# Four-layer transformer on one core: score maxima read one bank at a time, the last MLPs held behind attention, GpSimd given two DVE jobs

### What does this kernel compute?

```python
# x: (2, 512, 128) f32, 16 heads of 8, feed-forward 512
def attention_layer(x):                      # layers 0, 1, 2
    h = layernorm(x) * (1 + scale1) + shift1
    q, k, v = h @ Wq + bq, h @ Wk + bk, h @ Wv + bv
    q, k = q * cos + rot(q) * sin, k * cos + rot(k) * sin     # layers 1 and 2 only
    x = x + gate1 * (softmax(q @ k.T * s) @ v @ Wo + bo)
    h = layernorm(x) * (1 + scale2) + shift2
    return x + gate2 * (gelu(h @ W1 + b1) @ W2 + b2)
def last_layer(x):                           # layer 3, no attention
    n = where(mask, layernorm(x) * (1 + scale) + shift, 0)
    x = x + gate * where(mask, gelu(n @ A1) @ A2 + gelu(n @ B1) @ B2, 0)
    n = layernorm(x) * (1 + scale_f) + shift_f
    return x + gate_f * (gelu_tanh(n @ F1 + f1) @ F2 + f2)
```

### What was edited?

MAX banks go from four (read in pairs) to three (read one by one), EXP banks from three to four. The first step of job (6, half 1) and of job (7, half 0) waits in the order until the 14th and the 15th pair of exponentials of the last attention. Job 7 gets `xhat`, `hT` and `hid` of its own, in tiles no longer used. GpSimd adds the two products of the rotation and normalises one of the two token tiles of each half job; it also zeroes the second batch's q_stack, which ScalarE did. TensorE's warming products at the start read a zeroed tile of their own, and some are put behind the first two steps. The order's model has other weights, among them a higher price for a score product that stands alone.

```diff
-MAX_BANKS = 4
-EXP_BANKS = 3
+MAX_BANKS = 3
+EXP_BANKS = 4
-FIRST_PRODUCTS = 14
-SECOND_BATCH = 6.0
-EARLY_ANGLES = 3
+FIRST_PRODUCTS = [16, 2, 4]
+SECOND_BATCH = 4.0
+EARLY_ANGLES = 2
-READER MAX 1.14 (a pair of banks); AHEAD DVE 1.7, POOL 0.4, SP 0.5
-SLACK = {"ROWS": -1.7, "DENSE": -0.35, "PV": 0.7, "ANG": 0.2, "EXP": 0.4, "MAX": 0.4, "NEAR": 0.15, "BESIDE": 0.5, "ALONE": -0.25, "CHANGE": 0.0}
+READER MAX 0.607 (one bank); AHEAD DVE 0.95, POOL 1.35, SP 0.85
+SLACK = {"ROWS": -1.15, "DENSE": -0.35, "PV": 0.8, "ANG": 0.1, "EXP": 0.1, "MAX": 0.8, "NEAR": 0.15, "BESIDE": 0.5, "ALONE": 0.45, "CHANGE": 0.15, "LAST": 0.4}
+HOLD = {"61": 14, "70": 15}
...
         if name == "OT":
-            return need(("OG", ...), *([("WO", k - 1, half_of(h), 0)] if k > NB else []))
+            held = HOLD.get(f"{k}{h}", 0)
+            return need(("OG", ...), *([("WO", k - 1, half_of(h), 0)] if k > NB else []),
+                        *([("EXP", 2 * CHAINS - 1, held - 1, 1)] if held else []))
...
+    def partner(item, start, others):   # true where a score product of the other half can start with this one
...
-            favour = SLACK["BESIDE"] if beside else -SLACK["ALONE"]
+            favour = SLACK["BESIDE"] if beside else 0.0 if partner(item, start, others) else -SLACK["ALONE"]
...
-        xhat = sb("xhat", [P, 2, T, D])
-        hT = sb("hT", [P, 2, S])
-        hid = sb("hid", [P, 4, S])
+        # job LAST (k = 7): xhat and hT in work, hid in rot1
+            return xhat_12[:, slot, t, :] if slot < 2 else work[:, slot - 2, t * P:(t + 1) * P]
+            return hT_12[:, slot, :] if slot < 2 else work[:, slot, :]
+            return hid_12[:, c, :] if k < LAST else rot1[:, c // 2, c % 2, :]
...
-                    zero(q_stack[:, 1]..., q_zero[1])                               # ScalarE
+                        pool.memset(q_stack[:, 1]..., 0.0).then_inc(q_zero[1], 1)   # GpSimd
...
-                    for t in tiles:
+                    for t in tiles[:1] if shared(item[1:]) else tiles:              # DVE; GpSimd does tiles[1]
                         dve.tensor_scalar(xhat(slot, t), x[:, b, t, :], mv[...], rstd[...], ALU.subtract, ALU.mult)
...
-                    dve.tensor_tensor(work[:, m, cols], work[:, 2 + m, cols], work[:, 4 + m, cols], ALU.add)
+                pool.tensor_tensor(work[:, m, cols], work[:, 2 + m, cols], work[:, 4 + m, cols], ALU.add)
...
-                    dve.tensor_reduce(mx[:, G % 2, t, two columns], max_ps[:, two banks, :], AX_X, ALU.max, negate=True)
+                    dve.tensor_reduce(mx[:, G % 2, t, one column], max_bank(n), AX_X, ALU.max, negate=True)
```

More of the change, by code:

```diff
@@ L132 @@
 SWITCH, TO_READER, TO_ARRAY, TABLE, COPY = 0.095, 0.2, 0.1, 1.28, 2.4
-AHEAD = {"DVE": 1.7, "ACT": 0.4, "POOL": 0.4, "SP": 0.5}
-SLACK = {"ROWS": -1.7, "DENSE": -0.35, "PV": 0.7, "ANG": 0.2, "EXP": 0.4, "MAX": 0.4, "NEAR": 0.15, "BESIDE": 0.5, "ALONE": -0.25, "CHANGE": 0.0}
+AHEAD = {"DVE": 0.95, "ACT": 0.4, "POOL": 1.35, "SP": 0.85}
+SLACK = {"ROWS": -1.15, "DENSE": -0.35, "PV": 0.8, "ANG": 0.1, "EXP": 0.1, "MAX": 0.8, "NEAR": 0.15, "BESIDE": 0.5, "ALONE": 0.45, "CHANGE": 0.15, "LAST": 0.4}
+HOLD = {"61": 14, "70": 15}
 def with_counts(names, k, h):
@@ L272, in array_start @@
                 start = max(start, exp_read[-EXP_BANKS] + TO_ARRAY)
[L273 to L276, removed]
+        elif name in MAX_ITEMS:
+            start = max(start, bank_read[max_no[0] % MAX_BANKS] + TO_ARRAY)
         return start
@@ L324, in place @@
         elif name == "MAX":
+            done = on("DVE", done, READER[name])
+            bank_read[max_no[0] % MAX_BANKS] = done
+            max_no[0] += 1
             if half_pair[0] is None:
-                max_no[0] += max_no[0] % 2
                 half_pair[0] = item
             else:
[L329 to L332, removed]
                 half_pair[0] = None
@@ L339, in place @@
             if name in ("RK", "RQ"):
-                done = on("DVE", max(done, at["cosine", name[1], k, h]), 0.42)
+                done = on("POOL", max(done, at["cosine", name[1], k, h]), 0.75)
                 if name == "RK":
@@ L353, in place @@
         elif name in ENGINE_OF:
-            done = on(ENGINE_OF[name], ready, reader_time(item))
+            if name == "XH" and shared(item[1:]):
+                done = max(on("DVE", ready, 0.4), on("POOL", ready, 0.85))
+            else:
+                done = on(ENGINE_OF[name], ready, reader_time(item))
             if name == "SX":
@@ L394, in make_order, with slack @@
     heads = [0] * len(streams)
-    def slack(item, start):
+    def partner(item, start, others):
+        name, k, h, c = item
+        if name == "EXP" and c == 0 and len(exp_read) >= EXP_BANKS - 1 and exp_read[1 - EXP_BANKS] + TO_ARRAY <= start + 0.1:
+            return True
+        if name == "MAX" and half_pair[0] is None and bank_read[(max_no[0] + 1) % MAX_BANKS] + TO_ARRAY <= start + 0.1:
+            return True
+        return any(r[2][0] in ("EXP", "MAX") and r[2][0] != name and r[2][3] != c and r[0] <= start + 0.1 for r in others)
+    def slack(item, start, others):
         name = item[0]
@@ L400, in slack @@
             beside = shape[0] == 64 and array[1 - item[3]] > max(start, array[item[3]]) + 0.05
-            favour = SLACK["BESIDE"] if beside else -SLACK["ALONE"]
+            favour = SLACK["BESIDE"] if beside else 0.0 if partner(item, start, others) else -SLACK["ALONE"]
             if name == "EXP":
                 return free["ACT"] - start - ARRAY["EXP"] - TO_READER - SLACK["EXP"] - favour
-            return (-1.0 if half_pair[0] else free["DVE"] - start - 2 * ARRAY["MAX"] - TO_READER - SLACK["MAX"]) - favour
+            return free["DVE"] - start - ARRAY["MAX"] - TO_READER - SLACK["MAX"] - favour
         kind = 32 if name == "PV" else 128
-        return SLACK.get(name, SLACK["DENSE"]) - (SLACK["CHANGE"] if shape[0] == kind else 0.0)
+        return SLACK.get(name, SLACK["DENSE"]) - (SLACK["CHANGE"] if shape[0] == kind else 0.0) + (SLACK["LAST"] if item[1] >= CHAINS and name in PIECES else 0.0)
     while any(heads[n] < len(stream) for n, stream in enumerate(streams) if stream[0][0] != "WARM"):
@@ L414, in make_order @@
             name = item[0]
-            if half_pair[0] is not None and name in MAX_ITEMS:
-                continue
             if name == "MAX":
-                j = 1 - half_pair[0][3] if half_pair[0] else 0 if array[0] <= array[1] else 1
+                beside_exp = [1 - r[2][3] for r in ready_items if r[2][0] == "EXP"] if shape[0] != 64 or max(array) <= issue[0] else []
+                j = 1 - half_pair[0][3] if half_pair[0] else beside_exp[0] if beside_exp else 0 if array[0] <= array[1] else 1
                 item = item[:3] + (j,)
@@ L436, in make_order @@
         else:
-            _, n, item, ready = min((r for r in ready_items if r[0] <= first + SLACK["NEAR"]), key=lambda r: slack(r[2], first))
+            _, n, item, ready = min((r for r in ready_items if r[0] <= first + SLACK["NEAR"]), key=lambda r: slack(r[2], first, ready_items))
         heads[n] += 1
@@ L443, with shared @@
 EXP_ITEMS = ("EXP", "ROWS", "TR", "K", "Q", "V", "OT", "ANG", "W1", "W1S", "W1F")
-MAX_ITEMS = ("ADA0", "ADA1", "GATE", "OG", "WO", "RK", "RQ", "W2", "W2S", "W2F")
+MAX_ITEMS = ("MAX", "ADA0", "ADA1", "GATE", "OG", "WO", "RK", "RQ", "W2", "W2S", "W2F")
+def shared(norm):
+    return norm[1] in (0, 1) and norm[0] >= NB
 def next_gated(k, c):
@@ L467, in number_uses @@
             e += 1
[L468 to L472, removed]
         elif item[0] in MAX_ITEMS:
@@ L512 @@
 for _item in number_items("XH"):
-    SCALED[_item[1:]] = max(SCALED.values(), default=0) + len(tiles_of(_item[2]))
+    SCALED[_item[1:]] = max(SCALED.values(), default=0) + (1 if shared(_item[1:]) else len(tiles_of(_item[2])))
+SHARED_NO = {norm: n for n, norm in enumerate(norm for norm in SCALED if shared(norm))}
 COS_NO = {item: n for n, item in enumerate(i for i in number_items("K", "Q") if i[1] >= NB)}
@@ L522, in norms_by_half @@
 def norms_by_half():
-    seen, slot, earlier = [[] for t in range(T)], {}, {}
+    seen, slot, earlier = [[[] for t in range(T)] for _ in range(2)], {}, {}
     for k, h, c in NORM_NO:
-        slot[k, h, c] = len(seen[tiles_of(h)[0]]) % 2
-        earlier[k, h, c] = sorted({seen[t][-2] for t in tiles_of(h) if len(seen[t]) > 1})
+        own = seen[k == LAST]
+        slot[k, h, c] = 2 * (k == LAST) + len(own[tiles_of(h)[0]]) % 2
+        earlier[k, h, c] = sorted({own[t][-2] for t in tiles_of(h) if len(own[t]) > 1})
         for t in tiles_of(h):
-            seen[t].append((k, h, c))
+            own[t].append((k, h, c))
     return slot, earlier
@@ L585, in check_plan @@
             done = at["W2" + name[2:], k, h, 0]
-            assert here < done and not any(here < p < done for (m, kk, hh, _), p in at.items() if m in CHUNKS and set(tiles_of(hh)) & set(tiles_of(h)) and (m, kk) != (name, k)), (name, k)
```

(56 more changed lines are left out.)

50 lines of the change are left out of this document (22 added, 28 removed), and 2 rows, old and new, of the table READER.

### What does the profiler show before the change?

The page is one execution under the profiler, slowest core; times in us unless marked ns, Lnnn a source line. Parts: engine busy times, 40 slices in busy tenths (PEclk is TensorE's granted clock), DMA queues, the critical chain, the costliest instruction groups (busy, mean ns, idle before and its releaser), DMA issues.

```text
span 437.1 us, 10007 instructions
## 1 busy us (share of the span) xinstructions
PE 405.0 (93%) x3661; PEld 205.2 (47%) x3664; DVE 341.0 (78%) x616; ACT 334.1 (76%) x640; POOL 153.7 (35%) x246
## 2 busy tenths in 40 slices
PE   7989987989999999999999999999999999989786
PEld 3723433454544544553545444445445444445464
DVE  5486996889895899996889995989977888862432
ACT  6215876799888887886968957968868988898664
POOL 4359999104542025251250350251331110221222
PEclk9686999899999999999999998999999999999997
DMA  7600326200013000022000050000050000000000
GB/s 271 158 4 14 86 95 188 73 28 2 3 40 109 2 4 2 3 67 81 5 3 0 2 146 2 5 2 2 3 146 2 2 2 14 2 2 13 1 12 14
DMA packets 16176, 17.62 MB, mean 40 GB/s; under 512 B 2348, under 2 KB 14574, under 8 KB 15984
## 3 DMA queue, kind: packets, MB, share of 16 engines
q1 hardware_dynamic: 14832, 15.80, 12.6%
q10 hardware_dynamic: 1296, 1.18, 1.1%
HBM read 6.62 MB, written 0.52 MB: 16 GB/s over the span
## 4 chain that ended last, share of the span: by engine, by line
PE 69%; DVE 10%; ACT 10%; issue 6%; SPq 2%; DMA 1%; ACTq 1%; POOL 0%; POOLq 0%; DVEq 0%
PE pv_ps L1048 18%; PE exp_ps L872 12%; PE max_ps L863 9%; PE exp_ps L979 8%; PE max_ps L992 7%; DVE mx L1339 6%; ACT probs L1164 6%; PE exp_ps L838 4%; PE max_ps L838 2%; SPq L766 2%; ACT hT L1100 2%; PE exp_ps L913 2%; PE exp_ps L853 1%; PE exp_ps L1033 1%; PE max_ps L853 1%
## 5 line engine op out<-in xcount | busy, mean ns | idle before, releaser
L1339 DVE TENSOR_REDUCE mx<-max_ps 128x2 f32<-128x1024 f32 x192 | 227.0, 1216 | 25.2 <-PE max_ps L863 24.5
L1164 ACT ACTIVATE probs<-exp_ps 128x512 f32<-128x512 f32 x384 | 203.6, 600 | 40.5 <-PE exp_ps L872 40.0
L872 PE MATMUL exp_ps<-q_stack,k_stack 64*128 64x256 bf16 x768 | 113.6, 276 | 7.7 <-ACT probs L1164 4.6
L1048 PE MATMUL pv_ps<-probs,v_ones 128*32 128x256 f32 x1536 | 104.3, 390 | 1.1 <-ACT probs L1164 1.1
L863 PE MATMUL max_ps<-k_stack,q_stack 64*128 64x512 bf16 x384 | 90.8, 392 | 4.4 <-DVE mx L1339 2.0
L1359 POOL TENSOR_SCALAR var_eps<-mv 128x2 f32<-128x2 f32 (+2 forms) x33 | 6.4, 193 | 203.8 <-DVE mv L1198 203.4
L872 PEld LDWEIGHTS exp_ps<-q_stack,k_stack 64*128 64x128 bf16 x768 | 41.4, 94 | 73.9 <-ACT probs L1164 40.7
L1048 PEld LDWEIGHTS pv_ps<-probs,v_ones 128*32 128x32 f32 x1536 | 41.0, 110 | 40.1 <-issue 18.5
L979 PE MATMUL exp_ps<-hT,w 128*128 128x256 f32 (+1 forms) x144 | 41.7, 400 | 3.3 <-ACT hT L1100 1.5
L863 PEld LDWEIGHTS max_ps<-k_stack,q_stack 64*128 64x128 bf16 x384 | 25.5, 94 | 36.5 <-issue 17.5
L1138 ACT ACTIVATE hid<-exp_ps,vec 128x256 f32<-128x256 f32 (+1 forms) x72 | 28.8, 449 | 15.2 <-PE exp_ps L979 14.7
(11 more groups left out here) (108 smaller groups left out, 427.0 us busy)
## 6 DMA issues: line engine op xcount, KB each, us to landing
k_stack<-parts SPq DMA_DIRECT2D x36, 128.0 KB, 2.7
q_stack<-parts SPq DMA_DIRECT2D x30, 128.0 KB
w<-in_w_dram SPq DMA_DIRECT2D x4, 448.0 KB, 3.4
probs<-in_ada_dram SPq DMA_DIRECT2D x1, 1152.0 KB, 6.7
w<-in_w_dram SPq DMA_DIRECT2D x4, 256.0 KB, 2.8
probs<-in_rows_dram SPq DMA_DIRECT2D x1, 832.0 KB, 8.2
q_stack<-parts ACTq DMA_DIRECT2D x6, 128.0 KB
q_stack<-mrows SPq DMA_DIRECT2D x48, 4.0 KB
```

Source lines behind the costliest of these rows:

```text
L872: return pe.matmul(exp_bank(e)[:, of_two * HALF:(of_two + 1) * HALF], half(k_stack, b, pair, j)[:, kt * P:(kt + 1) * P], half(q_stack, b, ...
L1048: mm = pe.matmul(pv_ps[32 * j:32 * j + 32, cols_of(g // 2)], v_ones[:, b, kt, 4 * g + j, :], probs[:, (4 * i + j) % RING_P, cols_of(of_two ...
L1164: act.activation(probs[:, tile % RING_P, :], exp_bank(e), ACT.Exp, scale=SCORE_SCALE[hc // 2 // NB]).then_inc(exp_read, 1)
L1339: dve.tensor_reduce(mx[:, G % 2, t, 2 * (pair % 2):2 * (pair % 2) + 2], max_ps[:, n % MAX_BANKS:n % MAX_BANKS + 2, :], AX_X, ALU.max, nega ...
```

### What were the times without the change?

| | before |
|---|---|
| time, median of 3 runs (lowest to highest) | 439.36 us (437.28 to 439.55) |
| the profiled execution: its time, its span | 439.02 us, 437.1 us |
| TensorE busy (PE) | 405.0 us, 93% |
| VectorE busy (DVE) | 341.0 us, 78% |
| ScalarE busy (ACT) | 334.1 us, 76% |
| GpSimd busy (POOL) | 153.7 us, 35% |
| mean granted TensorE clock | 0.963 of full speed |
| chain that ended last | PE 69%, DVE 10%, ACT 10%, issue 6% |

### What was expected?

TensorE was taken to bound most of the span, DVE the first 60 us. Start, early DVE reads, paired score products and tail summed as -2 + 2.5 - 4 - 4 = -7.5 us, about 432 us, range 424 to 441.

### What happened to the run time?

New time over old: 0.951, so faster.

| | after |
|---|---|
| time, median of 4 runs (lowest to highest) | 418.77 us (414.31 to 424.4) |
| time before, median of 4 runs on the same chip | 438.94 us |
| ratio to before, 95% interval | 0.951 (0.943 to 0.960) |
| the profiled execution: its time, its span | 414.31 us, 412.5 us |

The kernel became faster by 4.9 per cent, about 21 us. The profiled execution is the fastest of the four, so its span shows about 4 us more of a gain than the median.

The account below looks back on a forecast made before the run.

Parts of the forecast that it names:

- The tail: At the end, the held jobs move some 12 us of work into holes, a third of it free: 4 us won.
- DVE's total stays even: Over the span, one-bank reads cost DVE 19 us more; GpSimd takes 12.6 us of tiles and about 6 us of adds.
- Score products in pairs: Four EXP banks and the price on lone score products let more run in pairs on TensorE: 4 us won.
- The start: Zeroing off ScalarE saves about 1 us, warming products about 1 more; DVE's reads lose 2.5 us in the first 60.
- The way to the slower side: One-bank reads nearer 0.68 us, DVE gains 28 us against 19 relieved, TensorE waits: about 444 us; chance of slower 0.17.

### Why the prediction fell short

The main cause of the measured outcome, as far as it can be shared out, is the hold of the last MLPs behind attention. With the hold alone taken away from the changed kernel, 12.6 of the 21 us came back (the intervals leave some 8 to 17), in an order that is the same for its first 1,095 of 1,325 items. The second is GpSimd's relief of DVE: with the two jobs given back to DVE, in wholly the same order, 7.1 us came back (some 3 to 11). With both taken away, in an order made anew, the kernel took 1.003 of the time before: the new banks, weights and start win nothing without these two. But the two are not enough without the rest. The old rule on score products that stand alone, put back by itself, cost more than either, 4.5 per cent or 19.7 us, so the removals add up to more than the gain and are no shares of it. The predicted direction was right; the predicted 7.5 us was about a third of what came.

- **The tail: 4 us foretold, 12.6 measured; the term that failed most.** It was reckoned that some 12 us of work moves from a stretch with TensorE and ScalarE nearly full into holes, and that the tail takes a third of it free. In the traces without and with the hold the last three of the twelve half attentions (one for each layer, batch and half of the tokens) got 24.8 us shorter and the tail behind them 12.0 us longer. So the mechanism, work moved into holes, was right, but twice as much moved, and half of it was free. What was left out is what the work cost where it stood. Without the hold ScalarE changed its function table for gelus between exponentials: the twelfth half attention took 36.67 us with ScalarE busy 33.18 us, eight table loads of 1.283 us among it; with the hold it took 18.48 us with none. Over the last three half attentions and the tail ten loads fewer, 12.8 us of ScalarE, stand beside 111.1 us instead of 123.9. That the two numbers agree is not proof that the loads alone make it: TensorE's busy time also fell there, from 107.5 to 100.6 us, and the granted clock was 0.96 in part of that stretch without the hold. The hold put into the kernel before saved nine loads there and no time (127.0 us, as against 127.2), so how much of the gain the loads make stays open. The price of a load was in the profile (1,283 ns each) and was not put into the sum. The Trainium skill, "ScalarE activation tables: per-element evaluation and per-set limits", section "What a function is on this engine", says that two functions in different sets are one load of 1283 ns apart; the trace agrees to the nanosecond.
- **DVE's total stays even, so its relief was counted as nothing: 7.1 us measured.** The first half was nearly right: reads by single banks cost DVE 15.2 us more, not 19, at 242.2 / 384 = 0.63 us each, and the relief was 15.7 us, taken as DVE's 344.3 us with the jobs back less the 328.6 us of the changed kernel. The step that failed is the conclusion from it. The relief acts on TensorE: with the jobs back, weight loads of maxima's products waited 43.9 us for DVE instead of 36.9, and between the first and the ninth half attention the same score products in the same order took 98.90 us of TensorE instead of 94.67, and that stretch 247.2 us instead of 242.2. The rest of the 7.1 us is not located.
- **Score products in pairs: 4 us foretold.** The products that read q_stack went from 158.5 to 149.7 us of TensorE, so more was won there than foretold. The rule on lone products is what holds that time down: with the old rule put back it was 161.8 us, while two other new orders under the new rule had 151.2 and 152.9. It did not show as time by itself: with the new banks, weights and start but neither hold nor GpSimd's jobs the products took 158.4 us and the kernel 1.003 of the time before. Part of the 9 us is DVE's relief.
- **The start: about even foretold, 2 us won and 2.5 us lost.** The two spans agree within 1.9 us (61.0 us before, 59.2 after), but the profiled execution after is a fortunate one. In the other seven traces of kernels with the new start it took 60.5 to 65.7 us, in six of them over 64, and in the three with the old start 59.8 to 61.0. So the start has more likely cost some 4 us than come out even; no run separates its parts.
- **The way to the slower side** said that a one-bank read costs nearer 0.68 us. One read does last 0.681 us, but reads that follow each other overlap, and each adds 0.63 us to DVE's busy time (384 reads, 242.2 us); DVE's total fell.

What stays open. The hold put into the kernel before by itself gave 0.998, nothing; and with the old banks and weights put back in the changed kernel the time was 1.026 of before. So the hold's 12.6 us are shown only with the new banks and weights around it. The traces side with that: with single-bank reads the last three half attentions and the tail took 110.8 to 122.2 us in five kernels with the hold and 123.9 and 124.8 us in two without; with pairs of banks 127.0 and 131.8 us with it, 127.2 and 124.9 without. How much of each figure is the order is not settled: moving one number of the order's model by a hundredth made the changed kernel 2.4 per cent slower, and the kernel before as well. Every variant but the one with DVE's jobs back has an order that is new in whole or in part, the one without the hold in its last sixth, so a part of the 12.6 us may belong to the order too. Of the 4.5 per cent of the old rule on lone products about half is no more than a new order cost elsewhere.

### What carries over to other kernels?

Work that needs another function table is dear between exponentials: in the half attention read here each of four visits cost two loads of 1.283 us, beside its busy time. Moving such work behind the exponentials went with 12.6 us in one kernel and with nothing in another, so look first at which engine is full in that stretch. An engine with 20 per cent of idle time can still lengthen the work of the one that bounds, if it is the one that gives buffers back (4.2 us of TensorE here): compare the bound engine's busy time for the same instructions. Where a model orders the work, move one of its numbers a little before you believe a difference of a few per cent between two orders.

### What did the runs show of the hardware?

The start took 59.2 us in the changed kernel's profiled execution and 65.1 us in that of the kernel without the hold, whose code and order are the same up to there. Windows of ten from 10 to 50 us, first the changed kernel:

```profile
10.00:20.00 10.00, 9.46 (x64) 8.17 (x60) 5.31 (x8) 2.61 (x5) 5.61 (x5) 0.83 0.88 209
20.00:30.00 10.00, 8.14 (x22) 1.96 (x23) 8.14 (x22) 0.03 (x1) 6.94 (x12) 0.66 0.03 7
30.00:40.00 10.00, 10.00 (x56) 3.86 (x54) 7.44 (x17) 6.92 (x15) 6.96 (x7) 1.00 0.09 20
40.00:50.00 10.00, 9.86 (x130) 4.63 (x131) 9.88 (x20) 9.10 (x20) 9.15 (x11) 1.00 0.27 75
```

and the kernel without the hold:

```profile
10.00:20.00 10.00, 8.14 (x64) 6.62 (x60) 5.48 (x8) 2.61 (x5) 6.51 (x7) 1.00 0.85 197
20.00:30.00 10.00, 7.63 (x16) 1.68 (x16) 7.30 (x20) 0.00 (x0) 6.04 (x11) 0.53 0.09 20
30.00:40.00 10.00, 10.00 (x34) 2.91 (x34) 5.26 (x13) 3.65 (x6) 5.74 (x6) 0.67 0.05 14
40.00:50.00 10.00, 9.54 (x85) 4.54 (x84) 8.16 (x14) 7.28 (x18) 9.15 (x11) 0.95 0.21 54
```

From 10 to 20 us TensorE was busy 9.46 us in the first, its clock already at 0.83, and 8.14 us in the second, at 1.00. The clock fell later in the second, to 0.53, nearly all at the lower of its two levels (1.2 of 2.4 GHz), and it came back about ten microseconds later. Between 30 and 40 us TensorE was busy all ten in both, but ran 34 products, as against 56. The kernel with DVE's jobs back has the same instructions and order here too; its start took 65.7 us, at 0.55 and 0.67 in the same two stretches as the second. Single executions of the same start can therefore differ by 6 us.
